# The linear-attention k norm computed ahead of the scores, with full-width matmuls

**Trace summary.** The page is one execution under the profiler, slowest core; times in us unless marked ns, Lnnn a source line. Parts: engine busy times, 40 slices in busy tenths (PEclk is TensorE's granted clock), DMA queues, the critical chain, the costliest instruction groups (busy, mean ns, idle before and its releaser), DMA issues.

```text
span 991.6 us, 18879 instructions
## 1 busy us (share of the span) xinstructions
PE 960.8 (97%) x5804; PEld 826.6 (83%) x5805; DVE 681.7 (69%) x1053; ACT 591.4 (60%) x966; POOL 271.7 (27%) x170
## 2 busy tenths in 40 slices
PE   8999899999999999999999999989999999999996
PEld 7888698989888987788888888768788888888885
DVE  6655655675567575677776675656668888778876
ACT  6544575657566665555555553541367787778773
POOL 2200231323132141333333300010124454454541
PEclk9999999999999999999999999999999999999999
DMA  9100453321331313222212106210578889999995
GB/s 314 58 1 1 105 187 107 106 54 52 106 106 53 88 40 120 85 85 85 85 64 84 42 21 234 71 43 1 218 274 262 290 276 354 344 339 293 307 333 166
DMA packets 76144, 145.09 MB, mean 146 GB/s; under 512 B 13540, under 2 KB 41060, under 8 KB 75856
## 3 DMA queue, kind: packets, MB, share of 16 engines
q1 hardware_dynamic: 68256, 132.53, 39.9%
q0 software_dynamic: 7856, 12.16, 5.4%
HBM read 146.86 MB, written 15.07 MB: 163 GB/s over the span
## 4 chain that ended last, share of the span: by engine, by line
PE 66%; SPq 11%; issue 8%; DMA 8%; DVE 4%; ACT 3%; DVEq 0%; ACTq 0%; POOLq 0%; POOL 0%
PE ps L327 17%; PE ps L329 17%; PE ps L328 17%; PE ps L712 6%; SPq L952 5%; DMA w_and_lists<-in_w 4%; SPq L1193 2%; PE ps L985 2%; DMA y_scratch<-ob,give 2%; PE ps L791 1%; SPq L1197 1%; DMA wo_raw<-in_owT 1%; SPq L1196 1%; DMA w_raw<-in_w 1%; PE ps L780 1%
## 5 line engine op out<-in xcount | busy, mean ns | idle before, releaser
L1010 DVE TENSOR_TENSOR w_l<-w_raw,w_h 128x1408 fp32r<-128x1408 f32 x76 | 122.0, 1624 | 32.9 <-ACT w_h L1006 19.6
L1006 ACT ACTIVATE w_h<-w_raw 128x1408 fp32r (+1 forms) x76 | 102.9, 1376 | 37.0 <-DMA w_raw<-in_w 29.6
L741 POOL TENSOR_TENSOR lw_l<-lw_raw,lw_h 128x1024 fp32r<-128x1024 f32 x32 | 77.4, 2433 | 134.4 <-ACT lw_h L737 129.6
L327 PE MATMUL ps<-w_h,xeT_h 128*128 128x352 f32 x288 | 97.4, 338 | 5.2 <-DVE w_l L1010 4.4
L328 PE MATMUL ps<-w_l,xeT_h 128*128 128x352 f32 x288 | 93.1, 323 | 0.0
L329 PE MATMUL ps<-w_h,xeT_l 128*128 128x352 f32 x288 | 92.9, 323 | 0.0
L1166 POOL DMA_INDIRECT xe<-xn_scratch,take x37 | 39.4, 1066 | 184.2 <-DVE give L1114 101.2
L1170 POOL DMA_INDIRECT y_scratch<-ob,give x34 | 80.2, 2359 | 21.5 <-issue 9.6
L327 PE MATMUL ps<-xT_hi,lw_h 128*128 128x512 f32 x192 | 77.5, 404 | 0.0
L329 PE MATMUL ps<-xT_hi,lw_l 128*128 128x512 f32 x192 | 76.0, 396 | 0.0
L328 PE MATMUL ps<-xT_lo,lw_h 128*128 128x512 f32 x192 | 75.5, 393 | 0.0
(11 more groups left out here) (327 smaller groups left out, 2692.2 us busy)
## 6 DMA issues: line engine op xcount, KB each, us to landing
w_raw<-in_w SPq DMA_DIRECT2D x78, 704.0 KB
w_and_lists<-in_w SPq DMA_DIRECT2D x39, 512.0 KB
w_and_lists<-in_w SPq DMA_DIRECT2D x39, 192.0 KB
rkB<-rk_scratch SPq DMA_DIRECT2D x56, 128.0 KB, 3.2
wq_raw<-in_Wq SPq DMA_DIRECT2D x8, 512.0 KB, 4.9
wo_raw<-in_Wo SPq DMA_DIRECT2D x16, 256.0 KB, 2.9
lw_raw<-in_kwT SPq DMA_DIRECT2D x8, 512.0 KB, 3.3
lw_raw<-in_qwT SPq DMA_DIRECT2D x8, 512.0 KB, 3.4
```

What stands on the lines that cost most here:

```text
L327: nc.tensor.matmul(out_ap, lh, rh, start=first, stop=False)
L741: e.tensor_tensor(lw_l[n][:, :, :], lw_raw[n][:, :, :], lw_h[n][:, :, :], ALU.subtract).then_inc(lw_ready[n], 1)
L1006: e.activation(w13_h[:, k, n, :, :], w13_raw[:, slot(raw), n, :, :], ACT.Copy).then_inc(w13_hi_s, 1)
L1010: e.tensor_tensor(w13_l[:, k, n, :, :], w13_raw[:, slot(raw), n, :, :], w13_h[:, k, n, :, :], ALU.subtract).then_inc(w13_ready, 1)
```

**Timings so far.**

| | before |
|---|---|
| time, median of 3 | 994.28 us (993.37 to 997.21) |
| the profiled execution's own time | 993.37 us |
| its span | 991.6 us |
| TensorE matmul (PE) busy | 960.8 us, 97% |
| TensorE weight load (PEld) busy | 826.6 us, 83% |
| VectorE (DVE) busy | 681.7 us, 69% |
| ScalarE (ACT) busy | 591.4 us, 60% |
| GpSimd (POOL) busy | 271.7 us, 27% |
| granted TensorE clock | 0.996 of full speed |

**Computes.**

```python
q = (hs @ q_w.T + q_b).reshape(B, L, nh, d)
k = (hs @ k_w.T + k_b).reshape(B, L, nh, d)
v = (hs @ v_w.T + v_b).reshape(B, L, nh, d)
beta = jax.nn.softplus(hs @ b_w.T + b_b)
qn, kn = _l2norm(q / scale), _l2norm(k / scale)
gv = beta[..., None] * v
...
attn = jnp.einsum('bnhid,bnhjd->bnhij', qc, kc)
out = jnp.einsum('bnhij,bnhjd->bnhid', attn * mask, gvc)
...
gate = jax.nn.silu(hs @ og_w.T)
out = out * gate
return out @ o_w.T + o_b
```

**Change tried.** The sums of the squared keys use the full 128 columns in one matmul in place of two halves of 64, and they write one column in each 128 of banks 0 and 1, in place of 8 columns of bank 6. They are issued right behind the second sum of the squared queries, ahead of the last two value tiles; the scores, which write the same banks, wait for the root of the k norm. In the first turn one gate projection moves ahead of the scores. The gate's two projections exchange banks 6 and 7, and the second no longer waits for the k norm. ScalarE takes the root earlier; VectorE scales the values before it masks the scores.

```diff
@@ -766,13 +766,13 @@
 
             for n in range(2):
                 for s in range(TT):
-                    for c in range(2):
-                        m = e.matmul(ps[c * SQ:(c + 1) * SQ, 6, n * TT + s:n * TT + s + 1],
-                                     kq_sq[:, n, s * P + c * SQ:s * P + (c + 1) * SQ], ones[:, 0:1], start=True, stop=True)
+                    m = e.matmul(ps[:, n, s * P:s * P + 1], kq_sq[:, n, s * P:(s + 1) * P], ones[:, 0:1],
+                                 start=True, stop=True)
             m.then_inc(k_ss_ps, 1)
 
         def la_pe_at(e, i):
 
+            e.wait_ge(k_norm, i + 1)
             for k in range(2):
                 for t in range(TT):
                     for n in range(2):
@@ -791,13 +791,6 @@
                     m = e.matmul(ps[:, 4 + k, tk], vt[:, t, hcol(k)], at[:, k, tk], start=True, stop=True)
                 m.then_inc(o_ps, 1)
             e.wait_ge(sg_ready, i * 2 + 2)
-
-        def la_pe_gate(e, i):
-
-            e.wait_ge(lw_ready[G_], i + 1)
-            la_proj(e, G_, 0, 7).then_inc(og_ps, 1)
-            e.wait_ge(k_norm, i + 1)
-            la_proj(e, G_, 1, 6).then_inc(og_ps, 1)
 
         def la_pe_first(e):
 
@@ -830,10 +823,12 @@
             la_pe_q_sum(e, 0, 0)
             la_pe_v(e, 0, 3)
             la_pe_q_sum(e, 0, 1)
+            la_pe_k_sum(e)
+            e.wait_ge(lw_ready[G_], 1)
+            e.wait_ge(sp_dve, 1)
+            la_proj(e, G_, 0, 6).then_inc(og_ps, 1)
             la_pe_at(e, 0)
-            la_pe_k_sum(e)
-            e.wait_ge(sp_dve, 1)
-            la_pe_gate(e, 0)
+            la_proj(e, G_, 1, 7).then_inc(og_ps, 1)
             la_pe_o(e, 0)
 
         def la_pe(e, i):
@@ -849,9 +844,11 @@
                 la_pe_v(e, i, t)
                 if t == 1:
                     la_pe_q_sum(e, i, 1)
+                    la_pe_k_sum(e)
             la_pe_at(e, i)
-            la_pe_k_sum(e)
-            la_pe_gate(e, i)
+            e.wait_ge(lw_ready[G_], i + 1)
+            la_proj(e, G_, 0, 6).then_inc(og_ps, 1)
+            la_proj(e, G_, 1, 7).then_inc(og_ps, 1)
             la_pe_o(e, i)
 
         def la_act(e, i, more):
@@ -866,15 +863,15 @@
                 e.activation(q_r[:, k, :], ps[:, 2 + k, :], ACT.Sqrt).then_inc(q_norm, 1)
                 if more and k == 0:
                     la_act_split(e, K_, i + 1)
+            e.wait_ge(k_ss_ps, i + 1)
+            e.activation(k_std[:, :, :], ps[:, 0:2, :].rearrange("p n (t s) -> p n t s", s=P)[:, :, :, 0], ACT.Sqrt).then_inc(k_norm, 1)
             if more:
                 la_act_split(e, Q_, i + 1)
-            e.wait_ge(k_ss_ps, i + 1)
-            e.activation(k_std[:, :, :], ps[:, 6, 0:2 * TT].rearrange("p (n t) -> p n t", n=2), ACT.Sqrt).then_inc(k_norm, 1)
-            if more:
+                e.wait_ge(v_ps, i * 2 + 2)
                 la_act_split(e, V_, i + 1)
             for k in range(2):
                 e.wait_ge(og_ps, i * 2 + (k + 1))
-                e.activation(sg[:, k, :], ps[:, 7 - k, :], ACT.Silu).then_inc(sg_ready, 1)
+                e.activation(sg[:, k, :], ps[:, 6 + k, :], ACT.Silu).then_inc(sg_ready, 1)
             if more:
                 la_act_split(e, G_, i + 1)
 
@@ -904,25 +901,25 @@
                 e.tensor_tensor(vt[:, 2 * g:2 * g + 2, :], ps[:, 4 + g, :].rearrange("p (t n) -> p t n", t=2),
                                 v_bias[:, bass.ds(i * 2 * P, 2 * P)].unsqueeze(1).to_broadcast([P, 2, 2 * P]),
                                 ALU.add).then_inc(v_biased, 1)
-            for k in range(2):
-                e.wait_ge(at_ps, i * 2 + (k + 1))
-                e.tensor_tensor(at[:, k, :].rearrange("p (t n) -> p t n", t=TT),
-                                ps[:, k, :].rearrange("p (t n) -> p t n", t=TT),
-                                mask[:, :].unsqueeze(1).to_broadcast([P, TT, P]), ALU.mult).then_inc(at_ready, 1)
-            e.wait_ge(k_norm, i + 1)
-            e.tensor_scalar(k_std[:, :, :], k_std[:, :, :], L2_EPS, None, ALU.max).then_inc(k_scaled, 1)
-            e.wait_ge(k_scaled, i * 3 + 1)
-            e.reciprocal(k_r[:, :, :], k_std[:, :, :]).then_inc(k_scaled, 1)
-            e.wait_ge(k_scaled, i * 3 + 2)
-            e.tensor_tensor(v_scale[:, :, :], k_r[:, :, :],
-                            beta[:, :, bass.ds(i * 2, 2)].rearrange("p t h -> p h t"), ALU.mult).then_inc(k_scaled, 1)
-            e.wait_ge(k_scaled, i * 3 + 3)
-            for g in range(2):
+                if g == 0:
+                    e.wait_ge(k_norm, i + 1)
+                    e.tensor_scalar(k_std[:, :, :], k_std[:, :, :], L2_EPS, None, ALU.max).then_inc(k_scaled, 1)
+                    e.wait_ge(k_scaled, i * 3 + 1)
+                    e.reciprocal(k_r[:, :, :], k_std[:, :, :]).then_inc(k_scaled, 1)
+                    e.wait_ge(k_scaled, i * 3 + 2)
+                    e.tensor_tensor(v_scale[:, :, :], k_r[:, :, :],
+                                    beta[:, :, bass.ds(i * 2, 2)].rearrange("p t h -> p h t"), ALU.mult).then_inc(k_scaled, 1)
+                    e.wait_ge(k_scaled, i * 3 + 3)
                 e.wait_ge(v_biased, i * 2 + (g + 1))
                 for t in (2 * g, 2 * g + 1):
                     v = vt[:, t, :].rearrange("p (h n) -> p h n", h=2)
                     m = e.tensor_tensor(v, v, v_scale[:, :, t].unsqueeze(2).to_broadcast([P, 2, P]), ALU.mult)
                 m.then_inc(v_ready, 1)
+            for k in range(2):
+                e.wait_ge(at_ps, i * 2 + (k + 1))
+                e.tensor_tensor(at[:, k, :].rearrange("p (t n) -> p t n", t=TT),
+                                ps[:, k, :].rearrange("p (t n) -> p t n", t=TT),
+                                mask[:, :].unsqueeze(1).to_broadcast([P, TT, P]), ALU.mult).then_inc(at_ready, 1)
             q_inverse(1)
             for k in range(2):
                 q_gate(k)
```

More of the change, by code:

```diff
@@ L906, in la_dve @@
                                 ALU.add).then_inc(v_biased, 1)
+                if g == 0:
[7 more added lines that the diff above has]
+                    e.wait_ge(k_scaled, i * 3 + 3)
+                e.wait_ge(v_biased, i * 2 + (g + 1))
+                for t in (2 * g, 2 * g + 1):
+                    v = vt[:, t, :].rearrange("p (h n) -> p h n", h=2)
+                    m = e.tensor_tensor(v, v, v_scale[:, :, t].unsqueeze(2).to_broadcast([P, 2, P]), ALU.mult)
+                m.then_inc(v_ready, 1)
             for k in range(2):
```

**Effect.** Run time went up by 0.60%.

| | before | changed |
|---|---|---|
| time, median of 7 | 994.28 us (993.15 to 997.21) | 1000.39 us (997.97 to 1003.64) |
| ratio to before | | 1.0060, 95% interval 1.0041 to 1.0079 |
| the profiled execution's own time | 993.37 us | 996.81 us |
| its span | 991.6 us | 995.1 us |
| TensorE matmul busy | 960.8 us | 967.1 us |

What follows compares the result with a forecast made beforehand. TensorE's own work was taken to set the time: seven turns at +0.2 us (+1.4 us), -0.6 us in the first, +0.4 us for possibly dearer loads, about +1.2 on 994.28, gave 995.5 us, range 992.3 to 999.0.

Steps and rivals of the forecast that it cites:

- TensorE sets the time here: Stage with the change: matmuls wait for scaled values only once, 1.9 us in the first turn; TensorE's own work remains.
- an earlier k norm brings nothing: Before the output matmuls: VectorE ends scaling 0.92 us early, so an earlier k norm hastens work TensorE does not await.
- the sums stay at 1.05 us: Sums of the squared keys: 32 records of 64 weight columns become 16 of 128, no change; held for likelier.
- The rule by columns: Sums of the squared keys: time goes by weight columns, so half as many records of double width cost the same.
- this other price: Sums: each record costs as one with 128 moving columns (16 in 1.95 us), adding 0.9 us a turn; held less likely.
- 0.4 us for it in the whole kernel: Allowance in the forecast's sum for the chance of dearer loads: 0.4 us added.
- the place costs 0.2 us a turn for a change of kind: Sums between float32r projections: one more change of kind every turn, 0.11 us, about 0.2 with the way in.
- the first turn gains 0.6 us: First turn: output matmuls can start one mask earlier, half of two masks in 1.28 us, -0.6 us.

**Why the prediction was wrong.**

The change was forecast at 995.5 us, with a chance of 0.85 of no difference above half a per cent; it measured 1000.39 us against 994.28 us, 6.1 us slower. The main cause is the full width of the sums of the squared keys. Put alone into the kernel before, with everything else left as it was, it made 1000.87 us against 994.03 us (+6.8 us) and moved the stage's end (the start of its last output matmul) by 6.4 us; the whole change moved it by 7.4 us, 6.1 us of it in the seven turns of the loop (7 x 0.87) and 1.4 us in the first. The full width alone is enough for the loss, but it is not the only part of the change that costs time: the last paragraphs say what the new place costs.

- **That TensorE sets the time here, and that an earlier k norm brings nothing: right.** The root was ready 2.6 us ahead of the scores, and no matmul of a turn of the loop started earlier for it.
- **That the sums stay at 1.05 us because the time goes by weight columns: this step failed.** A record of 128 weight columns and one moving column takes 0.106 us (1.70 us for 16), the same as the output matmuls' with 128 moving columns. One moving column is no cheaper, so the group costs 0.72 us more. The rule by columns was itself sound; what was misread was the row of before. Its 32 records of 64 columns at 0.031 us came from matmuls that alternated between the lower and the upper half of the output's partitions. With the same matmuls in another order, all lower halves first, the 32 records took 1.70 us, 0.053 us each. So the old form was no plain price of 64 columns to be doubled but one with an overlap in it, which the wide form loses. The forecast named this other price (the cost of the output matmuls' records, +0.9 us a turn) and held it for less likely; its sum has 0.4 us for it in the whole kernel. A turn grew by 0.87 us (28.34 - 27.47), 6.1 us over seven turns. That 0.9 and 0.87 lie so near is partly luck: the sums gave 0.72 us of it, the scores 0.10 us, and the 0.05 us left is spread over the steps between groups.
- **That the place costs 0.2 us a turn for a change of kind: too little by itself, and not added on top.** With half-width sums in the new place a turn grew by 0.33 to 0.37 us. With full-width sums a turn takes 28.35 us in the old place and 28.34 us in the new, so there the place added nothing. The scores, of 64 weight columns, show one such step: with half-width sums behind them they take 0.98 us to the next group, with anything of 128 columns behind them 1.08 us, full-width sums in the old place and a projection in the new.
- **That the first turn gains 0.6 us: wrong, its outputs start 1.4 us later.** The forecast took VectorE's operations at fixed times. In this turn GpSimd makes three subtractions of 2.4 us, from 396.6 to 403.7 us, and an operation of VectorE on 128x8 elements beside them can take 2.0 us in place of 0.2. Before, of the three small ones that make the scales, only the last did (2.01 us); in the changed kernel the first does too (1.96 us), and only the inverse between them stays at 0.20 us. So the chain begins 1.75 us earlier (399.41 against 401.16) and gains nothing: the scales are ready at 403.73 us, against 403.76 us. Behind them the new order has an addition of the bias (0.68 us) and the first mask (half of 1.28 us) still ahead of the outputs, which makes about the 1.4 us. The Trainium skill, "SBUF — State Buffer", section "Who interferes with whom", says that a VectorE instruction with two inputs in SBUF, the on-chip memory of the operands, contends with a GpSimd one that reads SBUF, as one in a two-port mode does, and calls this an exclusive lock: whichever issues first holds the shared ports for its whole instruction, and the other waits. The traces agree: in the changed kernel with half-width sums, a pair of scalings took 2.90 us beside a later subtraction and 0.76 us once that was held back by 5 us.

The parts do not add. With half-width sums in the new place the kernel took 1002.74 us, not the 997 us that 0.50 us less in each of seven turns would give (28.34 - 27.84): TensorE and ScalarE ran ahead in the first turn, GpSimd's next subtraction began at 405.31 us, in the middle of the scalings, and the outputs waited 5.12 us. In the changed kernel the gate projections are later, that subtraction begins at 407.51 us, and the scalings have passed. With VectorE's old order and half-width sums in the new place the kernel took 996.45 us against 993.12 us. So of the change's parts the width alone costs 6.8 us, the place alone with the old vector order 3.3 us, with the new order 8.7 us, and all together 6.1 us.

The Trainium skill, "TensorE: Matmul & The Clock Gate", section "LDWEIGHTS (loading the stationary operand)", has the load of P columns at P / 1.2 ns, and says that the columns count, not the contraction. An estimate from it is 0.107 us for 128 columns and 0.053 us for 64. The records at 0.106 us and, without alternation, at 0.053 us agree with it; at 0.031 us the alternating ones lie below it.

**What to carry to other kernels.**

Before halving the number of float32 matmuls by making each twice as wide, look at the start-to-start time of the old ones and at where they lie: two halves of the output's partitions in alternation overlapped here, and half as many full-width ones were slower (1.70 against 0.98 us), even for one moving column. An order of VectorE's operations is not to be costed by their usual durations where GpSimd works at the same time; lay the two timelines side by side, small operations above all. And where an engine is fully busy, an input made ready earlier is worth nothing, but the instructions moved for it can lose their neighbours' overlap.

**What the hardware showed that was not expected.**

- Float32 matmuls of 64 weight columns that alternate between the two halves of the output's partitions leave their records 0.031 us apart, and 0.053 us apart where they do not alternate, with 16 matmuls of the same sizes.
- Beside GpSimd's subtractions a VectorE operation on 128x8 elements can take 2.0 us, ten times its usual time, and it ends when the subtraction beside it does (in the first turn of the changed kernel at 403.73 us, and the subtraction at 403.70 us).
- The granted clock fell in the first turn. Behind the wait of 5.12 us it stood at 0.50 from 408 to 413 us, the lower level of 1.2 GHz, and the outputs took 3.75 us in place of the 2.05 us of the first turn before. In the changed kernel it fell without such a wait, after the sums of 1.84 us and a wait of 0.51 us ahead of them; the view of busy time of the changed kernel:

```profile
398.00:401.00 3.00, 3.00 (x9) 2.32 (x8) 3.00 (x3) 2.71 (x3) 3.00 (x2) 0.51 0.22 73
```

  One gate projection ran slow there, but the outputs behind it waited 0.8 us for VectorE all the same, so the kernel did not lose by it. The same sums stand in the other seven turns, where the clock was 1.00 throughout. With half-width sums behind the same wait (0.50 us), or with full-width sums in the old place, it was 1.00 in this stretch as well, in one trace each. So what made it fall there stays open.
